# Attention of a four-layer transformer: units reordered on three engines, causal scores of two heads in one matmul, fewer filler matmuls

**Profiler page.** One profiled execution on the slowest core, in us unless ns is written; L12 is line 12 of the kernel. 1 busy time (PEld: TensorE's weight loads), 2 busy tenths in 40 slices (PEclk: granted clock), 3 DMA queues, 4 the chain that ended last, 5 costly groups with the idle time before them and its releaser, 6 DMA issues.

```text
span 1033.5 us, 15598 instructions
## 1 busy us (share of the span) xinstructions
PE 875.4 (85%) x5533; PEld 605.7 (59%) x5574; DVE 634.2 (61%) x1341; ACT 375.8 (36%) x596; POOL 272.4 (26%) x339
## 2 busy tenths in 40 slices
PE   5389968889869808888699999999998798896998
PEld 2367745445457604555677777777776444553665
DVE  7666576677754585344555555555555677777544
ACT  3122236666603322444132232322222276664000
POOL 6444201111143231002014444444441011113020
PEclk9999968999969958999689999999999699998799
DMA  7523100000321000000033535353430000002001
GB/s 199 117 74 107 56 1 3 4 4 3 81 57 31 11 0 1 3 2 33 1 97 114 145 109 140 107 140 107 140 107 21 1 3 3 4 3 65 20 1 41
DMA packets 21141, 55.70 MB, mean 54 GB/s; under 512 B 4434, under 2 KB 8618, under 8 KB 20774
## 3 DMA queue, kind: packets, MB, share of 16 engines
q1 hardware_dynamic: 21084, 54.94, 18.7%
HBM read 51.46 MB, written 2.90 MB: 53 GB/s over the span
## 4 chain that ended last, share of the span: by engine, by line
PE 73%; DVE 15%; issue 6%; ACT 3%; POOL 1%; DMA 1%; SPq 0%; ACTq 0%; DVEq 0%; POOLq 0%
PE ps L79 14%; PE ps L80 13%; PE ps L81 13%; PE ps L887 7%; PE ps L1024 6%; PE ps L970 4%; DVE mx L1555 3%; PE ps L925 2%; PE ps L903 2%; DVE bst L1326 2%; PE ps L739 1%; PE ps L1120 1%; PE ps L944 1%; DVE root L1341 1%; PE ps L990 1%
## 5 line engine op out<-in xcount | busy, mean ns | idle before, releaser
L1555 DVE TENSOR_REDUCE mx<-ps 128x2 f32<-128x512 f32 (+1 forms) x320 | 196.5, 659 | 113.3 <-PE ps L925 68.7
L1264 ACT ACTIVATE e<-ps 128x1024 f32<-128x1024 f32 (+1 forms) x160 | 156.2, 983 | 56.1 <-PE ps L970 36.0
L79 PE MATMUL ps<-zhl,wh 128*128 128x512 f32 x352 | 144.4, 410 | 0.0
L628 POOL TENSOR_TENSOR wh<-raw,one 128x768 fp32r<-128x768 f32 (+1 forms) x48 | 69.2, 1441 | 276.0 <-PE ps L81 255.7
L80 PE MATMUL ps<-zhl,wh 128*128 128x512 f32 x352 | 141.2, 401 | 0.0
L81 PE MATMUL ps<-zhl,wl 128*128 128x512 f32 x352 | 140.8, 400 | 0.0
L1220 ACT CAST qT<-e 128x512 fp32r<-128x512 f32 x96 | 59.5, 620 | 207.9 <-DVE e L1495 195.4
L1502 DVE TENSOR_TENSOR qT<-e,qT 128x512 fp32r<-128x512 f32 x96 | 86.5, 901 | 65.9 <-ACT qT L1220 64.5
L1483 DVE TENSOR_TENSOR e<-e,ps 128x512 f32<-128x512 f32 x80 | 55.0, 688 | 78.9 <-PE ps L81 78.9
L631 POOL TENSOR_TENSOR wl<-raw,wh 128x768 fp32r<-128x768 f32 (+1 forms) x48 | 97.9, 2039 | 3.8
L887 PE MATMUL ps<-mask_k,identb 128*128 128x512 bf16 x253 | 75.9, 416 | 26.1 <-DVE mx L1555 19.4
(11 more groups left out here) (187 smaller groups left out, 1309.9 us busy)
## 6 DMA issues: line engine op xcount, KB each, us to landing
qT<-wsc SPq DMA_DIRECT2D x38, 512.0 KB, 4.1
raw<-in_experts SPq DMA_DIRECT2D x40, 384.0 KB, 4.4
kbuf<-kst SPq DMA_DIRECT2D x8, 832.0 KB
raw<-in_experts SPq DMA_DIRECT2D x8, 256.0 KB, 3.4
raw<-in_experts SPq DMA_DIRECT2D x4, 512.0 KB, 3.7
kbuf<-kst SPq DMA_DIRECT2D x2, 800.0 KB
qT<-mT SPq DMA_DIRECT2D x80, 8.0 KB
x<-in_x SPq DMA_DIRECT2D x2, 512.0 KB, 4.7
```

The costliest lines, as they stand in the source:

```text
L79: pe.matmul(out, Lh, Rh, start=start and first, stop=False, skip_group_check=True)
L628: pool.tensor_tensor(wh[:, eb, 0:cols], raw[:, eb, 0:cols], one[:, :].broadcast_to([P, cols]), ALU.mult).then_inc(sem(f"f{L}_hi{eb}"), 1)
L1264: act.activation(dst, src, ACT.Exp, scale=hd.scale).then_inc(sem(f"a_e{half}"), 1)
L1555: dve.tensor_reduce(columns, rows, AX_X, ALU.max).then_inc(sem("a_max"), 1)
```

**Timings so far.**

| | value |
|---|---|
| median of 3 runs | 1038.02 us (1035.84 to 1038.14) |
| the profiled execution | 1035.33 us, span 1033.5 us |
| mean granted TensorE clock | 0.927 |
| TensorE matmuls busy | 875.4 us (85%) |
| VectorE busy | 634.2 us (61%) |
| ScalarE busy | 375.8 us (36%) |
| GpSimd busy | 272.4 us (26%) |
| fillers (L887) | 253 matmuls, 75.9 us busy |

**Task.**

```
def _L1_xattn_ref(q, k, v):            # layer 3 is the same
    qh = q.reshape(B, S, KV, G, D).transpose(0, 2, 3, 1, 4)      # KV 8, G 4, D 8
    scores = jnp.einsum('bkgsd,bktd->bkgst', qh, kh) / scale
    weights = jax.nn.softmax(scores, axis=-1)
    out = jnp.einsum('bkgst,bktd->bkgsd', weights, vh)
def _L2_xattn_ref(q, k, v, q_norm_w, k_norm_w, w_out):           # KV 4, G 4, D 16
    ...
    scores = jnp.einsum('bgnqd,bgkd->bgnqk', qg, k) * scale
    scores = jnp.where(causal, scores, jnp.asarray(-1e+30, scores.dtype))
    attn = jax.nn.softmax(scores, axis=-1)
    out = jnp.einsum('bgnqk,bgkd->bgnqd', attn, v)
    return out.transpose(0, 3, 1, 2, 4).reshape(B, T, C) @ w_out.T
...
x = x + _L1_xattn_ref(_layernorm(x, axis=-1), ctx_512, ctx_512)
x = x + _L1_ffn_ref(_layernorm(x, axis=-1), ...)
```

**Patch.** In the non-causal layers the query transposes move from the end of an odd iteration to its start, on TensorE and on ScalarE. The transpose of the maxima and its copy move from the end of an even iteration to between its two halves, and the copy of a group's output moves to between the halves of an even iteration, one half earlier. `plan` gives the ring's banks out in the new order. GpSimd splits the maxima before it adds a finished group, and adds it one step later. In all layers an iteration from the fifth on has one filler; before it had four in the non-causal layers and two in the causal one. In the causal layer the two heads that share a key operand are written by one matmul of 512 or 256 columns instead of two.

```diff
--- before.py
+++ after.py
@@ -45,6 +45,7 @@
 ST_BANK = 3
 OT_BANK = 7
 LAG = 4
+EXTRA = 1
 G_BANK, U_BANK, LOGIT_BANK = 4, 5, 7
 ROUTED = (12, 8, 32, 8)
 ROUTER_AT = (0, 12, 20, 52)
@@ -146,6 +147,12 @@
             g = (s - 7) // 2 if s % 2 else -1
         return g if 0 <= g < self.groups else None
 
+    def out_at(self, s):
+
+        if self.causal:
+            return self.group_at(s)
+        return (s - 6) // 2 if s % 2 == 0 and 0 <= (s - 6) // 2 < self.groups else None
+
     def late(self, n):
 
         first = (0, 2) if self.causal else (2, 5)
@@ -162,20 +169,36 @@
         if marked:
             self.marks[key] = len(self.marks) + 1
 
+    def take_max(self, s, pair):
+        if s < self.units:
+            for c in (2 * pair, 2 * pair + 1):
+                self.take(("max", s, c), "a_max", self.chunk0 + s * self.chunks + c + 1)
+
+    def take_step(self, s):
+        if self.step_at(s) is not None:
+            self.take(("mT", self.step_at(s)), "a_mT", self.step0 + self.step_at(s) + 1)
+
+    def take_rows(self, s):
+        for n in self.tb_at(s):
+            self.take(("tb", n), "qT_ready", self.tb0 + n + 1)
+
     def plan(self):
 
         for n in self.tb_at(-1):
             self.take(("tb", n), "qT_ready", self.tb0 + n + 1)
         for s in self.iterations():
-            if s < self.units:
-                for c in range(self.chunks):
-                    self.take(("max", s, c), "a_max", self.chunk0 + s * self.chunks + c + 1)
-            if self.step_at(s) is not None:
-                self.take(("mT", self.step_at(s)), "a_mT", self.step0 + self.step_at(s) + 1)
+            if not self.causal:
+                self.take_rows(s)
+            self.take_max(s, 0)
+            if not self.causal:
+                self.take_step(s)
+            self.take_max(s, 1)
+            if self.causal:
+                self.take_step(s)
             if self.group_at(s) is not None:
                 self.take(("sum", self.group_at(s)), "a_div", self.group0 + self.group_at(s) + 1)
-            for n in self.tb_at(s):
-                self.take(("tb", n), "qT_ready", self.tb0 + n + 1)
+            if self.causal:
+                self.take_rows(s)
             tail = s - self.units
             if self.L == 1 and tail == 0:
                 for i in (0, 1):
@@ -674,11 +697,11 @@
                                            .rearrange("p (i u d) -> p i u d", u=2, d=8), ALU.add
                                            ).then_inc(sem("a_done"), 1)
 
-                for n in range(hd.steps + 3):
-                    if not hd.causal and 0 <= n - 3 < hd.groups:
-                        add(n - 3)
+                for n in range(hd.steps + 4):
                     if n < hd.steps:
                         split_max(n)
+                    if not hd.causal and 0 <= n - 4 < hd.groups:
+                        add(n - 4)
                     for t in hd.late(n):
                         low(t)
 
@@ -985,11 +1008,10 @@
                     for r in (0, 1):
                         pe.matmul(banks[r][:, :, 0:P], identb[:, :], mask_k[:, 0:S], start=True, stop=False,
                                   skip_group_check=True)
-                    for i in (0, 1):
-                        for r in (0, 1):
-                            ins = pe.matmul(banks[r][:, i, :], kbuf[rows[r], k, b * S + tt * P:b * S + (tt + 1) * P],
-                                            qT[rows[r], b, 2 * k + i, tt * P:S], start=False, stop=i == 1,
-                                            skip_group_check=True)
+                    for r in (0, 1):
+                        ins = pe.matmul(banks[r], kbuf[rows[r], k, b * S + tt * P:b * S + (tt + 1) * P],
+                                        qT[rows[r], b, 2 * k:2 * k + 2, tt * P:S], start=False, stop=True,
+                                        skip_group_check=True)
                     ins.then_inc(sem(f"a_st{tt}"), 1)
 
                 def scores_in(U, half):
@@ -1049,21 +1071,27 @@
                     to_rows(n, 4 if n else 0)
                 for s in hd.iterations():
                     sU, vU = s - LAG, s - LAG - 1
-                    extra = 4 if not hd.causal or s < LAG else 2
+                    extra = 4 if s < LAG else EXTRA
+                    if not hd.causal:
+                        for n in hd.tb_at(s):
+                            to_rows(n, extra)
                     scores_in(sU, 0)
                     if s < hd.units:
                         queries_in(s)
                     maxima_in(s, 0)
                     values(vU, 0)
                     values(vU, 1)
+                    if not hd.causal and hd.step_at(s) is not None:
+                        turn_max(hd.step_at(s), extra)
                     scores_in(sU, 1)
                     maxima_in(s, 1)
-                    if hd.step_at(s) is not None:
+                    if hd.causal and hd.step_at(s) is not None:
                         turn_max(hd.step_at(s), 0 if hd.tb_at(s) else extra)
                     if hd.group_at(s) is not None:
                         turn_sums(hd.group_at(s))
-                    for n in hd.tb_at(s):
-                        to_rows(n, extra)
+                    if hd.causal:
+                        for n in hd.tb_at(s):
+                            to_rows(n, extra)
                     tail = s - hd.units
                     if L == 1 and tail == 0:
                         turn_keys()
@@ -1238,6 +1266,25 @@
                     act.wait_ge(sem("ring_full"), hd.full(("tb", n)))
                     act.copy(qf[:, n * 512:(n + 1) * 512], ps[:, hd.bank(("tb", n)), :]).then_inc(sem("qT_ready"), 1)
 
+                def sums_out(s):
+
+                    g = hd.out_at(s)
+                    if g is not None:
+                        done = g + 1 if hd.causal else 2 * g + 2
+                        act.wait_ge(sem("a_pv"), hd.unit0 + done)
+                        if g >= 2:
+                            act.wait_ge(sem("ring_full"), hd.full(("sum", g - 2)))
+                        act.copy(ot[:, g % 2, :], ps[:, OT_BANK, 0:S]).then_inc(sem("a_ot"), 1)
+
+                def max_out(s):
+
+                    n = hd.step_at(s)
+                    if n is not None:
+                        act.wait_ge(sem("ring_full"), hd.full(("mT", n)))
+                        if n >= 2:
+                            act.wait_ge(sem(hd.m_sem(n - 2)), 32 * hd.m_uses(n - 2))
+                        act.copy(mT[:, n % 2, :], ps[0:32, hd.bank(("mT", n)), 0:P]).then_inc(sem("a_mT"), 1)
+
                 for n in hd.tb_at(-1):
                     rows_out(n)
                 if L != 2:
@@ -1247,12 +1294,11 @@
                 for s in hd.iterations():
                     sU = s - LAG
                     tail = s - hd.units
-                    g = hd.group_at(s)
-                    if g is not None:
-                        act.wait_ge(sem("a_pv"), hd.unit0 + s - LAG - 1)
-                        if g >= 2:
-                            act.wait_ge(sem("ring_full"), hd.full(("sum", g - 2)))
-                        act.copy(ot[:, g % 2, :], ps[:, OT_BANK, 0:S]).then_inc(sem("a_ot"), 1)
+                    if hd.causal:
+                        sums_out(s)
+                    else:
+                        for n in hd.tb_at(s):
+                            rows_out(n)
                     for half in (0, 1):
                         if 0 <= sU < hd.units:
                             act.wait_ge(sem(f"a_st{half}"), hd.unit0 + sU + 1)
@@ -1262,14 +1308,13 @@
                             dst = e[:, sU % 2, half, 0:2 * w].rearrange("p (a b) -> p a b", a=2)
                             src = ps[:, ST_BANK + 2 * half:ST_BANK + 2 * half + 2, 0:w]
                             act.activation(dst, src, ACT.Exp, scale=hd.scale).then_inc(sem(f"a_e{half}"), 1)
-                    n = hd.step_at(s)
-                    if n is not None:
-                        act.wait_ge(sem("ring_full"), hd.full(("mT", n)))
-                        if n >= 2:
-                            act.wait_ge(sem(hd.m_sem(n - 2)), 32 * hd.m_uses(n - 2))
-                        act.copy(mT[:, n % 2, :], ps[0:32, hd.bank(("mT", n)), 0:P]).then_inc(sem("a_mT"), 1)
-                    for n in hd.tb_at(s):
-                        rows_out(n)
+                        if not hd.causal and half == 0:
+                            sums_out(s)
+                            max_out(s)
+                    if hd.causal:
+                        max_out(s)
+                        for n in hd.tb_at(s):
+                            rows_out(n)
                     for t in hd.high_at(s):
                         high(L, t)
                     if L == 2 and tail == 0:
```

**Predicted.** TensorE was taken to set the rate in the non-causal attentions. Savings of 28 us (fillers), 3 us (new order), 2 us (causal fillers) and 0 to 1 us (joined scores) made 33 us: 1005 us, range 992 to 1024.

**Effect.** Run time went up by 1.6%.

The kernel after takes 1053.66 us (median of 4 runs, 1051.49 to 1056.24) against 1037.84 us before: ratio 1.0158, 95% interval 1.0128 to 1.0187. These runs are slower by 1.6%, which is clear of their noise; the forecast was 1005 us. The profiled execution has a span of 1050.5 us at a mean granted clock of 0.883 (before 1033.5 us at 0.927).

The account below looks back on a forecast made before the run.

Parts of the forecast that it names:

- One unit takes 3.76 us and TensorE sets the rate: Non-causal attentions: a unit of four maxima reductions takes 3.76 us, paced by TensorE, busy 86%; VectorE alone needs 2.85 us.
- The gain of dropping three of four fillers: Non-causal layers, 162 fillers dropped at about 0.21 us each: 34 us, of which 28 us booked.
- The new order shortens stalls: 3 us: Moved query transposes and maxima's transpose shorten stalls such as the 0.68 us wait for a bank: 3 us saved.
- The causal layer: 2 us for the fillers, 0 to 1 us for the joined scores: Causal layer: eleven fewer fillers save 2 us; joining two heads halves only weight loads, which overlap matmuls, saving 0 to 1.
- With 83% of busy time the clock should hold: Attention with fewer fillers: TensorE busy about 20.8 of 25 us, 83%, expected to hold the granted clock.
- The strongest way to a slower kernel was the clock, at 1065 us: Clock halves for half of 54 attention units: about +44 us, less 17 us, gives 1065 us; chance of slower 0.10.

**Why the prediction was wrong.**

**The main cause of the slower time is TensorE's clock, lost in two places.** In the profiled execution of the kernel after, attention of layer 1 took 6.1 us more than before, and the last expert block 20.6 us more; everything else together took 9.7 us less. In both places TensorE is busy without a gap and stands at 0.50, that is 1.2 GHz: 143 matmuls between 180 and 200 us instead of 201, and 100 between 960 and 1010 us instead of 170.

**The last block's 20.6 us are not the price of anything that the change does there.** The block repeats a round of seven matmuls, a bias one and six others, every 3.58 us at the lower clock, and how many rounds pass before the clock rises depends on when the block starts. Shifting it shows this. Five matmuls of 8 columns, 1.1 us, ahead of this block turned the kernel before from 1036.2 into 1058.8 us, by a rise after 47.3 us instead of 4.1 (19.0 of the 22.6 us are in the block). The same five in a variant of the kernel after (four fillers up to the twelfth iteration) moved the rise from 43.7 to 11.5 us and the time from 1039.7 to 1031.1 us; ten of them gave 1024.3 us, with one run of five at 1054.5. The same five matmuls did harm in one kernel and good in the other, so it is not their own work that counts. In all ten traces, of every kernel made, the rise comes at the same place of a round: eight times at the matmul after the bias one, twice at the bias one itself (it took 0.62 and 0.49 us there, 0.79 at the lower clock). What in a round holds the rise back was not measured. The change shortened what lies ahead of the block, so its start moved; that this made the rise late is concluded from the shifts, and the same kernel after has runs of 1020.5 us in which, by their mean clock of 0.919, it must have come early. Sixteen fillers in the gap ahead of the block did not help, the rise still came after 40.1 us; but they ended 9.8 us ahead of the block, and the clock had fallen again.

**In layer 1 the fewer fillers do have a part.** From the fifth iteration on the kernel after has one filler each, and that is when its clock has only just risen: it was 1.00 from 162 to 164 us and back at 0.50 at 165 us, where it stayed until about 213 us. How soon it comes back differs from run to run: the same code took 139.2 us for layer 1 in one trace and 126.9 us in another. The ten traces taken together are clearer. Where four fillers stay up to the twelfth iteration or further (six traces), the clock rises for good 16 to 22 us after the first maxima of the layer; where one is left from the fifth iteration on (four traces), it does so after 24, 29, 48 and 65 us. With four fillers up to the twelfth iteration attention of layer 1 took 128.1 us, and ten runs lay within 4.7 us (1037.4 to 1042.1), where ten of the kernel after spread by 35 us (1020.5 to 1055.7). Four fillers are useful until the clock is up; one per iteration held it at 1.00 in the rest of layer 1 and in layer 3. Layer 3 did not need the four: there the clock rose 24 us after the first maxima in the kernel after and 22 us in the kernel before.

In numbers: the forecast was 33 us faster and the result 16 us slower, 49 us apart. Of these 20.6 us are the last block, 12.3 us the late clock in layer 1 (139.2 instead of 126.9 us), and 16 us are savings that are not there even when the clock rises early (13.7 + 3.2 us instead of 33).

The prediction, point by point:

- *One unit takes 3.76 us and TensorE sets the rate.* It held in kind. The gain of dropping three of four fillers was put at 0.63 us a unit, 34 us in all, of which 28 were booked. Where the clock stays at 1.00, two units took 7.54 us before and 7.15 us after, so a unit became only 0.20 us shorter, 11 us in 54 units. The lengths of the layers say much the same: 7.5 us less in layer 3, and 6.2 us in layer 1 in the trace where the clock rose early, 13.7 us where 28 were booked. This term was put at about twice its size. Filler time was counted as time saved, but VectorE and TensorE wait for each other through the three banks: in 50 us of layer 3 the matmuls that feed the reductions are busy 1.12 us a unit before and 1.46 us after, and their weight loads wait 3.4 us for VectorE to free a bank, where they had not waited for it before.
- *The new order shortens stalls: 3 us.* Hardly borne out. The waits of TensorE's matmuls for VectorE in these 50 us of layer 3 (4.9 us in seven times, up to 0.8 us) are gone, but the time is not. With all fillers in, two units took 7.80 us in the new order against 7.54 in the old one, though two long ones of 8.02 and 8.65 us are gone too; with the fewer fillers 7.15 against 7.21 us. Layer 3 took 125.4 us with the fewer fillers alone and 125.9 us with both.
- *The causal layer: 2 us for the fillers, 0 to 1 us for the joined scores.* Right in both parts: with the fewer fillers alone the layer took 2.3 us less (88.5 instead of 90.8), with the joined scores alone 0.9 us less (89.9), with both 3.2 us less.
- *With 83% of busy time the clock should hold.* This is the step that failed, and with it the unsaid one that the clock of all other stages stays as it was. The argument was read from the page of before, where slices with a low clock had TensorE at 7 tenths or less, or lay just behind such a slice. Busy share is no evidence that the clock will rise: at the lower clock the same work fills more of the time, so a slow stretch looks fully busy (143 matmuls in 20.0 busy us, where the kernel before did 201 in 17.4). Holding a clock that is up and raising one that is low were treated as one thing; one filler per iteration did the first, and in layer 1 not reliably the second. The Trainium skill, page "TensorE: Matmul & The Clock Gate", section "What's actually happening", states that the low rate is the default and that activity releases it. The trace agrees that a stretch with little work has the low clock (a mean of 0.59 between 360 and 380 us in the kernel before, with TensorE busy 1.1 of 20 us), and differs for the rise: 50.8 us of matmuls without a gap passed before it came, so the measurement decides.
- *The strongest way to a slower kernel was the clock, at 1065 us.* The right mechanism, given a chance of 0.10 and priced in the attention alone, at 44 us; there it cost 12.3 us. The forecast looked only at stages that the change touches; 20.6 us came from one that it doesn't.

Where the clock rises early the kernel after seems to be the faster one: its fastest run took 1020.5 us, at a mean clock of 0.919, where the fastest of the 13 runs of the kernel before beside it took 1034.3 us. This run was not traced, but the savings of the attentions in the traces (6.2, 3.2 and 7.5 us) add up to as much.

**What to carry to other kernels.**

Fillers that keep TensorE's clock should be counted by purpose: more of them until the clock is up, few once it is. Here that held for layer 1; layer 3 rose as fast with one. Before forecasting any change of timing, look for later stages that enter at the low clock and repeat with a fixed period: here a shift of 1.1 us ahead of such a stage was worth -8.7 us in one kernel and +22.6 us in another. When a change of 1 or 2% is judged, compare the length of each stage and its granted clock in both traces, and let the unchanged kernel run again, before the order of the work is blamed or praised.

**What the runs showed of the hardware that was not expected.**

- TensorE stayed at 1.2 GHz for 50.8 us of uninterrupted matmuls (61.6 us in the variant with ten small ones), and rose after 4.1 us in the same instructions started at another moment.
- 16 fillers of 512 columns, done in 5.1 us, did not keep the clock up over the 9.8 us between them and the next stage, of which TensorE was busy 5.5 us: the clock stood at 0.50 from 4 us ahead of the stage and rose 40.1 us into it.
- In all ten traces of this study the rise inside the last expert block came at one of two neighbouring matmuls of its round of seven, the bias one (twice) or the one after it (eight times), though it came 3.6 to 61.6 us into the block. What in a round holds the rise back was not measured.
